# Second layer of a decoder kernel: masked attention reordered, rounding of the last weights moved, and the last feed-forward in twelve one-tile units

## The chip, the cores and the metric

The kernel runs on the 8 cores of one Trainium2 chip. Each core has four of the 32 sequences and its own copy of all weights, and no core waits for another. The metric is the device time in microseconds (us) of the slowest core. The engines are TensorE (PE, with its weight loads shown as PEld), VectorE (DVE), ScalarE (ACT), GpSimd (POOL) and SyncE (SP), which here only issues transfers.

## The reference, cut to what matters

```python
x = x + _L0_attn_ref(_layernorm(x), ...)     # attention with ternary weights
x = x + _L0_xattn_ref(_layernorm(x), ctx_512, ctx_512)
x = x + _L0_ffn_ref(_layernorm(x), ...)      # 64 experts and a shared one
x = x + _L1_attn_ref(_layernorm(x), ...)     # masked (causal) attention, 16 heads of 16
x = x + _L1_xattn_ref(_layernorm(x), ...)    # latent attention to ctx_512
x = x + _L1_ffn_ref(_layernorm(x), ...)      # below
return x

def _L1_ffn_ref(x, gate_w, up_w, down_w, gate_scale, up_scale, down_scale):
    def _quantized_matmul(x, w, scale):
        wq = w.astype(jnp.float8_e4m3fn).astype(x.dtype)
        y = jnp.einsum('bsi,io->bso', x, wq)
        return y * scale
    gate = jax.nn.silu(_quantized_matmul(x, gate_w, gate_scale))
    up = _quantized_matmul(x, up_w, up_scale)
    return _quantized_matmul(gate * up, down_w, down_scale)
```

`x` is 32 sequences of 64 tokens and 256 channels; the last feed-forward has 768 hidden channels.

## The kernel before

A core has 256 tokens, kept as two tiles (`TILE`, index `u`) of 128 tokens by 256 channels. The program is written engine by engine; the order on each engine is the order of its code, and semaphores (`S....`) tie the engines together. The stages follow each other as in the reference.

**Expert loop.** The 66 half-width experts of the first layer are 33 pairs (`PAIRS`, index `p`). For each pair PE does twelve matmuls (`expert_in`, L603), one for the routing weights (L613; four narrower ones, L617, for the last pair) and six (`expert_out`, L629). ACT takes the silu (L1004), splits the weights of pair p+5 into a high float16 part and copies the hidden values to float16. DVE makes the hidden values (L1517, L1522) and the low part of the weights of pair p+5 (`split_lo`, L1235; `AHEAD` is 5, so the last five pairs have none). POOL makes the low part of the hidden values (L1180).

**Rounding.** The weights of the last feed-forward come as six chunks (`FCHUNKS`) of 128x768 float32 and are rounded to float8 steps by DVE: six instructions a chunk, "exponent" L1491, "step" L1495, "add" L1497, "subtract" L1499, "test" L1501, "guard" L1503. These 36 pieces stand in the list `ROUNDING`; `round_to(n)` issues those up to number n. Before the change the first twelve (exponent and step of every chunk) are issued in the expert loop, one each in pairs 19 to 30, and the other 24 at places of the second layer that the table `ROUND` names. `f_ready` counts the finished chunks; the four first hold the gate and up weights, the two last the down weights.

**Masked attention.** Per tile: transposed `x` times the projection (`causal_in`, L665), transposes of q and k (`causal_qkT`, L353), scores (L469) after a matmul that writes the mask, maximum and subtraction on DVE (`less_max`, L1224 and L1226), transposes and exponentials, `attend` (L479), output projection (L506). Its key operand is built by ACT and POOL.

**Latent attention** follows, with `latent_out` (L745) as its last matmuls. `latent_add` (L1585) adds their result to `x`.

**Last feed-forward.** `x` is normalised (statistics on DVE, the power -0.5 on POOL, L1127), transposed, and split in float16 high and low parts (`xT_hi`, `xT_lo`). Then come `FC` = 6 steps of 128 hidden channels for both tiles together: `ffn_in` (L772, eight matmuls of 256 columns), `ffn_silu` on ACT (L1104), `ffn_hidden` on DVE (L1598), high part on ACT, low part on DVE (L1606), `ffn_out` (L780, four matmuls). The outputs are scaled (L1609), added to `x` (L1612) and stored. `keep_warm` issues matmuls on zeros (L366, L369) where PE would wait.

## Time and profile before

| | |
|---|---|
| median of 3 runs | 227.51 us (227.44 to 227.72) |
| profiled execution | 228.33 us |
| its span, first to last instruction, slowest core | 226.4 us |
| spans of the other seven cores | 223.7 to 224.8 us |
| granted TensorE clock | 0.999 to 1.000 |
| busy, PE / DVE / ACT / POOL | 202.5 / 172.2 / 121.4 / 60.5 us |

The span is that of the slowest core; the profiled time has 1.9 us around it. Busy times are sums over stages with different limits, so which engine sets the pace has to be read stage by stage. All positions below are us from the start of the span. On the slowest core the expert loop ends at 156.5, the masked attention at about 182, the latent attention at about 210.

### The profile page before, as it was taken

What the parts mean: (1) busy time and instruction counts of PE and PEld (TensorE: products, weight loads), DVE (VectorE), ACT (ScalarE), POOL (GpSimd) and SP (SyncE); (2) the same over time, 40 slices, a digit from 0 to 9 for tenths busy, and PEclk for the clock granted to TensorE, in tenths of its full rate; (3) what the DMA queues carried; (4) which work ended last, traced back from release to release, by engine and by line L of the source; (5) the groups of instructions that cost most, each with busy time, mean ns of one, the idle gap of its engine ahead of it and who ended that gap; (6) DMA issues with size and microseconds to landing.
All of it is one profiled execution on the core that took longest, in us unless ns stands there. A gap on an engine that the chain in (4) does not pass through costs nothing.

```text
span 226.4 us, 4864 instructions; the slowest of 8 cores (223.7 to 226.4 us)
## 1 busy us (share of the span) xinstructions
PE 202.5 (89%) x1837; PEld 151.2 (67%) x1837; DVE 172.2 (76%) x388; ACT 121.4 (54%) x285; POOL 60.5 (27%) x89
## 2 busy tenths in 40 slices
PE   0179999999899897999999998898899999999993
PEld 0135778885357384888888886685456668888481
DVE  2598739888849689968898999985769943896464
ACT  2555386345494267898887775434275213364171
POOL 4106069001051303433444333332130010340100
PEclk9999999999999999999999999999999999999999
DMA  6999899941003505999999830000000000000001
GB/s 129 200 204 171 250 270 312 363 131 60 0 0 103 224 4 140 283 346 267 291 315 291 257 116 3 1 3 0 0 0 3 0 4 0 0 3 0 0 0 49
DMA packets 14392, 27.15 MB, mean 120 GB/s; under 512 B 2528, under 2 KB 7456, under 8 KB 13856
## 3 DMA queue, kind: packets, MB, share of 16 engines
q1 hardware_dynamic: 14080, 25.78, 40.0%
q10 hardware_dynamic: 288, 1.05, 1.4%
q8 instruction: 15, 0.25, 0.4%
q14 instruction: 9, 0.07, 0.1%
HBM read 26.56 MB, written 0.26 MB: 118 GB/s over the span
## 4 chain that ended last, share of the span: by engine, by line
PE 53%; DVE 24%; issue 8%; ACT 5%; DMA 4%; POOL 3%; SPq 1%; POOLq 0%; DVEq 0%; ACTq 0%
PE PS L603 11%; PE PS L629 6%; PE PS L353 5%; PE PS L366 5%; DMA wreg<-l0w_dram 4%; DVE wreg L1235 4%; PE PS L708 3%; PE PS L396 3%; PE PS L772 2%; PE PS L403 2%; PE PS L665 2%; PE PS L479 2%; DVE hid L1517 2%; DVE wreg L1491 2%; PE PS L716 2%
## 5 line engine op out<-in xcount | busy, mean ns | idle before, releaser
L603 PE MATMUL PS<-xT_hi,wreg 128*128 128x256 f16 x264 | 48.3, 273 | 0.0
L1180 POOL TENSOR_TENSOR hid<-hid 128x256 f16<-128x256 f32 x33 | 27.9, 846 | 50.1 <-ACT hid L796 50.1
L603 PE MATMUL PS<-xT_lo,wreg 128*128 128x256 f16 x132 | 36.0, 273 | 0.0
L366 PE MATMUL PS<-zeros 128*128 128x512 bf16 x113 | 33.8, 392 | 0.0
L1235 DVE SCALAR_TENSOR_TENSOR wreg<-stage,wreg 128x768 f16<-128x768 f32 x33 | 31.2, 950 | 0.0
L629 PE MATMUL PS<-wreg,hid 128*128 128x256 f16 x198 | 28.4, 273 | 2.9 <-POOL hid L1180 2.0
L603 PEld LDWEIGHTS PS<-xT_hi,wreg 128*128 128x128 f16 x264 | 25.8, 98 | 3.2 <-issue 0.2
L796 ACT ACTIVATE wreg<-stage 128x768 f16<-128x768 f32 x33 | 27.3, 835 | 0.1
L796 ACT ACTIVATE hid<-hid 128x256 f16<-128x256 f32 x37 | 15.4, 416 | 18.4 <-DVE hid L1522 17.2
L629 PEld LDWEIGHTS PS<-wreg,hid 128*128 128x128 f16 x198 | 17.9, 98 | 8.5 <-POOL hid L1180 4.7
L1224 DVE TENSOR_REDUCE st<-PS 128x8 f32<-128x512 f32 x16 | 11.0, 685 | 12.6 <-PE PS L469 6.4
L1517 DVE SCALAR_TENSOR_TENSOR hid<-PS,hid 128x256 f32<-128x256 f32 x33 | 13.8, 419 | 7.0 <-ACT hid L1004 6.8
L366 PEld LDWEIGHTS PS<-zeros 128*128 128x128 bf16 x113 | 11.2, 104 | 10.4 <-issue 4.2
L353 PE MATMUL PS<-cst,E 128*128 128x128 f32 x68 | 10.6, 286 | 8.3 <-ACT E L796 7.5
L1127 POOL TENSOR_TENSOR rstds<-rstds,nhalf 128x2 f32<-128x2 f32 x6 | 4.2, 696 | 48.5 <-DVE rstds L1216 48.5
L796 ACT ACTIVATE opT<-PS 128x256 f32<-128x256 f32 (+1 forms) x16 | 6.6, 436 | 16.2 <-PE PS L353 16.2
L353 PEld LDWEIGHTS PS<-cst,E 128*128 128x128 f32 x68 | 8.0, 145 | 10.9 <-DMA cst<-consts_dram 7.5
L1522 DVE TENSOR_TENSOR hid<-PS,hid 128x256 f32<-128x256 f32 x33 | 14.0, 424 | 1.1
L603 PEld LDWEIGHTS PS<-xT_lo,wreg 128*128 128x128 f16 x132 | 12.9, 98 | 1.5
L1004 ACT ACTIVATE hid<-PS 128x256 f32<-128x256 f32 x33 | 12.3, 374 | 1.9 <-PE PS L603 1.6
L1226 DVE TENSOR_TENSOR E<-PS,st 128x512 f32<-128x512 f32 x16 | 11.1, 692 | 0.6
L820 ACT ACTIVATE PT<-PS 128x512 f32<-128x512 f32 x12 | 6.8, 599 | 5.4 <-PE PS L353 5.4
(215 smaller groups left out, 393.1 us busy)
## 6 DMA issues: line engine op xcount, KB each, us to landing
stage<-experts_dram SPq DMA_DIRECT2D x33, 384.0 KB, 5.8
wreg<-ffn_w_dram SPq DMA_DIRECT2D x6, 384.0 KB, 6.0
wreg<-wq_dram SPq DMA_DIRECT2D x2, 1024.0 KB, 9.1
wreg<-woT_dram SPq DMA_DIRECT2D x2, 1024.0 KB, 15.8
wreg<-l0w_dram SPq DMA_DIRECT2D x4, 256.0 KB, 7.8
wreg<-wkcqT_dram SPq DMA_DIRECT2D x8, 128.0 KB, 5.1
kq<-picks_dram ACTq DMA_DIRECT2D x2, 512.0 KB, 7.1
wreg<-wqrT_dram SPq DMA_DIRECT2D x4, 192.0 KB, 6.8
```

The costliest lines, as they stand in the source:

```text
L353: last = pe.transpose(dst[:, k * P:(k + 1) * P], src, ident)
L366: pe.matmul(PS[:, bank, :].rearrange("p (a n) -> p a n", a=2), zeros[:].bitcast(BF16)[:, 0:P], rep(zeros[:].bitcast(BF16), 2), start=True, ...
L603: last = pe.matmul(ps_gu[s][:, TOK * h:TOK * h + TOK], w16[:, w + off:w + off + P], xT[:, c], start=(k == 0), stop=(k == 5))
L629: last = pe.matmul(acc[u], h[s][:, u * P:u * P + P], w16[:, w + off:w + off + D], start=(p == 0 and k == 0), stop=(p == PAIRS - 1 and k == ...
L796: return act.activation(o, i, ACT.Copy, **kw)
L1004: act.activation(b_sg[p % 2], ps_gu[p % GU][:, 0:TOK], ACT.Silu, scale=1.0 / WSCALE).then_inc(S.sg, 1)
L1180: pool.tensor_tensor(b_lo[p % 2], b_h[p % 2], b_hi[p % 2], ALU.subtract).then_inc(S.h_lo, 1)
L1224: o.step((u, h), dve.tensor_reduce(half(T[u].rmax, h), g16(half(ps, h), SEQ), AX.X, ALU.max))
L1226: dve.tensor_tensor(g16(half(E[u], h), SEQ), g16(half(ps, h), SEQ), b3(half(T[u].rmax, h), SEQ), ALU.subtract).then_inc(sub_done, 1)
L1235: dve.scalar_tensor_tensor(w16[:, w + WCOLS:w + 2 * WCOLS], stage[:, p % STAGES], WSCALE, w16[:, w:w + WCOLS], ALU.mult, ALU.subtract).the ...
L1517: r.step(s, dve.scalar_tensor_tensor(b_a[s], ps_gu[p % GU][:, TOK:2 * TOK], 1.0 / WSCALE, b_sg[s], ALU.mult, ALU.mult))
L1522: dve.tensor_tensor(b_h[s], ps_rw[s], b_a[s], ALU.mult).then_inc(S.h32, 1)
```

## The change

- The rounding list is now in chunk order (all six pieces of chunk 0, then of chunk 1 and so on). In the expert loop five pieces are issued, in the last five pairs, in place of twelve from pair 19 on; the other 31 go to the places of the new `ROUND`.
- Masked attention: tile 0's scores are issued before tile 1's transposes and its v projection; DVE takes tile 0's maxima between the two v copies; ACT copies tile 1's k and q apart; both `attend` follow the last transpose; fewer warm matmuls.
- Last feed-forward: tile 0 is added, normalised and transposed while PE still has the second half of tile 1's `latent_out`; then twelve units (`UNITS`: six steps for tile 0, six for tile 1) of 128 tokens by 128 channels, on four score banks and six buffers, three units ahead; the warm run of 20 is gone; tile 1's transposes stand ahead of unit 5, tile 0's scaled add after unit 7's low part.

```diff
-ROUNDING = [(what, c) for c in range(FCHUNKS) for what in ("exponent", "step")]
-ROUNDING += [(what, c) for c in range(FCHUNKS) for what in ("add", "subtract", "test", "guard")]
-ROUND = dict(xT=16, v=(20, 20), probs=23, y=26, q_xT=28, probs1=32, add=36)
+ROUNDING = [(what, c) for c in range(FCHUNKS) for what in ("exponent", "step", "add", "subtract", "test", "guard")]
+IN_FIRST = 2 * DC * FFN // WCOLS
+ROUND = dict(xT=10, v=(14, 14), probs=16, y=18, q_xT=26, probs1=32, stats0=33, norm0=35, add=36)
...
-WARM1 = dict(xT=24, qkv=2, scores=2, probs=4, y=3, yT=7, out=3, q_xT=20, q=3, lprobs=(2, 2, 0, 0), m_xT=20, ffn=5)
+WARM1 = dict(xT=24, qkv=2, scores=2, probs=(4, 4, 3, 0), yT=7, out=3, q_xT=20, q=3, lprobs=(2, 2, 0, 0), m_xT=20, ffn=5)
...
+UNITS = [(u, m) for u in TILE for m in range(FC)]
+UNIT_SLOTS = 6
+GU_SLOTS = 4
+UNITS_AHEAD = 3
+NEXT_TILE_AT = 5
...
+        unit = [hid[j // 2][:, 512 * (j % 2):512 * (j % 2) + 384] for j in range(UNIT_SLOTS)]
+        unit_gu = [PS[:, bank, 0:TOK] for bank in (4, 5, 1, 3)]
...
+            keep_warm(WARM1["qkv"], 5)
+            pe.wait_ge(S.a_xT, TILES + 1)
+            causal_in(0, 0, 2 * D, S.a_qkv_ps)
+            causal_in(0, 2 * D, 3 * D, S.c_v_ps)
+            causal_qkT(0)
+            pe.wait_ge(S.a_xT, TILES + 2)
+            causal_in(1, 0, 2 * D, S.a_qkv_ps)
+            causal_scores(0)
+            causal_qkT(1)
+            causal_in(1, 2 * D, 3 * D, S.c_v_ps)
+            keep_warm(WARM1["scores"], 5)
+            causal_scores(1)
             for u, h in HALVES:
-                if (u, h) == (1, 1):
-                    attend(0, 1, vbc, HD + 1)
-                keep_warm(WARM1["probs"], 5)
+                keep_warm(WARM1["probs"][2 * u + h], 5)
                 probs_T(u, h, S.a_sub, count(1, u, h), S.a_pt_ps)
-            keep_warm(WARM1["y"], 5)
+            attend(0, 1, vbc, HD + 1)
             attend(1, 1, vbc, HD + 1)
...
+            latent_out(1, 0)
+            ffn_T(0)
+            latent_out(1, 1)
+            keep_warm(WARM1["ffn"], 1)
             pe.wait_ge(S.b_done, TILES)
-            pe.wait_ge(S.f_ready, FCHUNKS)
-            for m in range(3):
-                ffn_in(m)
...
+            pe.wait_ge(S.f_ready, IN_FIRST)
+            for i in range(UNITS_AHEAD):
+                ffn_in(i)
+            for i in range(len(UNITS)):
+                if i + UNITS_AHEAD == NEXT_TILE_AT:
+                    ffn_T(1)
+                if i + UNITS_AHEAD < len(UNITS):
+                    ffn_in(i + UNITS_AHEAD)
+                if i == 0:
+                    pe.wait_ge(S.f_ready, FCHUNKS)
+                ffn_out(i)
...
+            for u in TILE:
+                pool.wait_ge(S.m_var, u + 2)
+                pool.tensor_tensor(rstds[:, u:u + 1], rstds[:, u:u + 1], nhalf[:, u:u + 1], ALU.pow).then_inc(S.m_rstd, 1)
...
-                if p > FFN_PAIR:
-                    round_to(min(p - FFN_PAIR, 2 * FCHUNKS))
+                if p >= PAIRS - AHEAD:
+                    round_to(p - (PAIRS - AHEAD) + 1)
...
+            ffn_moments(0)
+            round_to(ROUND["stats0"])
+            ffn_norm(0)
+            round_to(ROUND["norm0"])
+            ffn_xT_lo(0)
+            round_to(ROUND["add"])
+            ffn_moments(1)
+            ffn_hidden(0)
+            ffn_norm(1)
+            for i in range(len(UNITS)):
+                if i + 1 == NEXT_TILE_AT:
+                    ffn_xT_lo(1)
+                if i + 1 < len(UNITS):
+                    ffn_hidden(i + 1)
+                ffn_hidden_lo(i)
+                if i == FC + 1:
+                    ffn_add(0)
+            ffn_add(1)
```

The order on DVE in the expert loop, before, from pair 24 on: the low part of the weights (L1235) is followed by one rounding piece in each pair.

```order
L1235 SCALAR_TENSOR_TENSOR wreg<-stage,wreg 128x768
L1495 TENSOR_SCALAR wreg<-wreg 128x768
L1517 SCALAR_TENSOR_TENSOR hid<-PS,hid 128x256
L1522 TENSOR_TENSOR hid<-PS,hid 128x256
L1235 SCALAR_TENSOR_TENSOR wreg<-stage,wreg 128x768
L1491 TENSOR_SCALAR wreg<-wreg 128x768
```

The same engine at the end of the changed loop (where L1543 and L1548 are the two hidden-value instructions, L1517 to L1527 the pieces): the pieces stand only where no L1261 (the former L1235) is left.

```order
L1261 SCALAR_TENSOR_TENSOR wreg<-stage,wreg 128x768
L1543 SCALAR_TENSOR_TENSOR hid<-PS,hid 128x256
L1548 TENSOR_TENSOR hid<-PS,hid 128x256
L1517 TENSOR_SCALAR wreg<-wreg 128x768
L1543 SCALAR_TENSOR_TENSOR hid<-PS,hid 128x256
L1548 TENSOR_TENSOR hid<-PS,hid 128x256
L1521 TENSOR_SCALAR wreg<-wreg 128x768
```

What moved: no pair has both an L1235 and a piece any more.

DVE between the latent attention and the first unit, in the changed kernel, with the semaphores waited for (L1612 the add, L1617 to L1621 the statistics of one tile, L1245 the normalising, L1256 `xT_lo`, L1523 to L1529 the last pieces):

```order
L1612 TENSOR_TENSOR x<-x,PS 128x256 [waits l_o_ps]
L1617 BN_STATS st<-x 128x6 [waits l_done]
L1619 BN_AGGR moment<-st 128x2 [waits dve_own4]
L1621 TENSOR_SCALAR rstds<-moment 128x1 [waits dve_own4]
L1523 TENSOR_TENSOR wreg<-wreg 128x768 [waits dve_own5]
L1245 TENSOR_SCALAR xn<-x,moment,rstds 128x256 [waits m_rstd]
L1525 TENSOR_TENSOR fw<-wreg 128x768 [waits dve_own5]
L1527 TENSOR_SCALAR wreg<-fw 128x768 [waits dve_own5]
L1256 TENSOR_TENSOR xT_lo<-PS,xT_hi 128x2x128 [waits m_hi]
L1529 TENSOR_TENSOR fw<-fw,wreg 128x768 [waits dve_own5]
L1612 TENSOR_TENSOR x<-x,PS 128x256 [waits l_o_ps]
```

What moved: the normalising of tile 0 now stands ahead of tile 1's add, and a two-input piece (L1523) is issued while POOL has tile 0's power to do.

## Rows read from the trace of the kernel before

**Rows 1.** Timeline of DVE in the expert loop: start, us, engine, line, operation.

```profile
137.79 0.95 DVE L1235 SCALAR_TENSOR_TENSOR wreg<-stage,wreg 128x768 f16<-128x768 f32 x1
138.66 1.03 DVE L1495 TENSOR_SCALAR wreg<-wreg 128x768 f32<-128x768 f32 x1
...
140.39 0.95 DVE L1235 SCALAR_TENSOR_TENSOR wreg<-stage,wreg 128x768 f16<-128x768 f32 x1
...
148.20 0.55 DVE L1495 TENSOR_SCALAR wreg<-wreg 128x768 f32<-128x768 f32 x1
```

**Rows 2.** Timeline of PE in the expert loop.

```profile
119.78 0.27 PE L603 MATMUL PS<-xT_hi,wreg 128*128 128x256 f16 x1
...
132.22 0.27 PE L603 MATMUL PS<-xT_hi,wreg 128*128 128x256 f16 x1
...
136.72 0.39 PE L629 MATMUL PS<-wreg,hid 128*128 128x256 f16 x2 [0.34 <-POOL hid L1180]
...
151.84 0.27 PE L603 MATMUL PS<-xT_hi,wreg 128*128 128x256 f16 x1
```

**Rows 3.** Timeline of DVE in the masked attention.

```profile
168.94 0.69 DVE L1224 TENSOR_REDUCE st<-PS 128x8 f32<-128x512 f32 x1 [1.78 <-PE PS L469]
...
173.64 0.69 DVE L1226 TENSOR_TENSOR E<-PS,st 128x512 f32<-128x512 f32 x1
...
179.41 0.96 DVE L1499 TENSOR_TENSOR fw<-wreg 128x768 f16<-128x768 f32 x1
...
181.11 0.42 DVE L1558 TENSOR_TENSOR x<-x,PS 128x256 f32<-128x256 f32 x1
```

**Rows 4.** DVE's groups by line, 158 to 211 us: busy, mean ns.

```profile
L1497 DVE TENSOR_TENSOR wreg<-wreg 128x768 f32<-128x768 f32 x6 | 5.8, 960 | 0.0
...
L1503 DVE TENSOR_TENSOR fw<-fw,wreg 128x768 f16<-128x768 f16 x6 | 3.3, 557 | 0.2
...
L1501 DVE TENSOR_SCALAR wreg<-fw 128x768 f16<-128x768 f16 x6 | 2.2, 359 | 0.2
```

**Rows 5.** Timeline of DVE in the latent attention.

```profile
189.58 0.69 DVE L1224 TENSOR_REDUCE st<-PS 128x8 f32<-128x512 f32 x1 [4.69 <-PE PS L716]
...
204.60 0.42 DVE L1585 TENSOR_TENSOR x<-x,PS 128x256 f32<-128x256 f32 x1 [0.68 <-PE PS L745]
...
209.87 0.42 DVE L1585 TENSOR_TENSOR x<-x,PS 128x256 f32<-128x256 f32 x1 [1.55 <-PE PS L745]
```

**Rows 6.** Timeline of POOL in the second layer.

```profile
192.70 1.04 POOL L1193 TENSOR_TENSOR E<-E,st 128x512 f32<-128x512 f32 x1 [9.44 <-DVE st L1569]
...
199.37 2.76 POOL L1193 TENSOR_TENSOR E<-E,st 128x512 f32<-128x512 f32 x2 [2.62 <-DVE st L1569]
211.33 0.69 POOL L1127 TENSOR_TENSOR rstds<-rstds,nhalf 128x2 f32<-128x2 f32 x1 [9.20 <-DVE rstds L1216]
```

**Rows 7.** Chain that ended last, in order of time: start, us, what.

```profile
153.31 0.22 PE PS L617 x4
```

**Rows 8.** ACT's groups by line and shape, 160 to 226 us.

```profile
L796 ACT ACTIVATE values<-qkv 64x128 f32<-64x128 f32 x8 | 2.5, 310 | 0.1
...
L796 ACT ACTIVATE hid<-hid 128x256 f16<-128x256 f32 x4 | 1.6, 407 | 0.0
```

**Rows 9.** DVE's groups by line and shape, 211 to 226 us.

```profile
L1598 DVE SCALAR_TENSOR_TENSOR hid<-PS,fsc,hid 128x256 f32<-128x256 f32 x4 | 1.9, 484 | 2.4 <-ACT hid L1104 2.3
L1606 DVE TENSOR_TENSOR hid<-hid 128x256 f16<-128x256 f32 x4 | 1.7, 416 | 0.0
```

**Rows 10.** Timeline of DVE at the end.

```profile
222.72 0.76 DVE L1609 TENSOR_TENSOR E<-PS,dsc 128x256 f32<-128x256 f32 x2 [0.49 <-PE PS L780]
223.40 0.75 DVE L1612 TENSOR_TENSOR x<-x,E 128x256 f32<-128x256 f32 x2
```

**Rows 11.** Timeline of PE early in the program.

```profile
12.65 0.56 PE L433 MATMUL PS<-wsum,ones 128*128 128x3 f32 x2 [4.09 <-DVE wsum L1200]
...
13.94 2.29 PE L366 MATMUL PS<-zeros 128*128 128x512 bf16 x5
```

More of the change, by code:

```diff
@@ L1200, in magnitudes, with moments @@
                 return dve.tensor_reduce(wsum[:, m:m + 1], l0raw[:, m], AX.XY, ALU.add, apply_absolute_value=True)
-            def moments(o, var, n, after=None, update=None, between=None):
+            def moments(o, var, n, after=None, update=None):
                 for u in TILE:
@@ L1208, in moments @@
                     o.step(u, dve.bn_stats(T[u].bn, x[:, u]))
-                    if between is not None and u == 0:
-                        between()
                 for u in TILE:
@@ L1541, in _ @@
                 round_to(ROUND["v"][u])
-            for u, h in HALVES:
-                less_max(o, u, h, S.a_s_ps, count(1, u, h), S.a_sub)
+                less_max(o, 0, u, S.a_s_ps, count(1, 0, u), S.a_sub)
+            for h in range(2):
+                less_max(o, 1, h, S.a_s_ps, count(1, 1, h), S.a_sub)
             round_to(ROUND["probs"])
@@ L1585, in latent_add, with ffn_moments @@
                 dve.tensor_tensor(x[:, u], x[:, u], ps_y[u][:, 0:D], ALU.add).then_inc(S.l_done, 1)
-            moments(o, S.m_var, 0, S.l_done, latent_add, lambda: round_to(ROUND["add"]))
-            for u in TILE:
-                dve.wait_ge(S.m_rstd, 2)
+            def ffn_moments(u):
+                latent_add(u)
+                dve.wait_ge(S.l_done, u + 1)
+                o.step(u, dve.bn_stats(T[u].bn, x[:, u]))
+                o.mine(u)
+                o.step(u, dve.bn_aggr(moment[:, u], T[u].bn))
+                o.mine(u)
+                dve.tensor_scalar(rstds[:, u:u + 1], moment[:, u, 1:2], EPS, None, ALU.add).then_inc(S.m_var, 1)
@@ L1600, in _, with ffn_hidden @@
[L1600 to L1610 removed]
+            def ffn_hidden(i):
+                m, j = UNITS[i][1], i % UNIT_SLOTS
+                dve.wait_ge(S.f_sg, i + 1)
+                dve.scalar_tensor_tensor(u_h[j], unit_gu[i % GU_SLOTS][:, P:2 * P], fsc[:, FC + m:FC + m + 1], u_sg[j], ALU.mult, ALU.mult).then_inc(S.f_h32, 1)
@@ new lines, in _ @@
+            round_to(ROUND["stats0"])
[6 more added lines that the diff above has]
+            ffn_norm(1)
+            for i in range(len(UNITS)):
+                if i + 1 == NEXT_TILE_AT:
+                    ffn_xT_lo(1)
+                if i + 1 < len(UNITS):
+                    ffn_hidden(i + 1)
+                ffn_hidden_lo(i)
+                if i == FC + 1:
+                    ffn_add(0)
```

133 lines of the change are left out of this document (59 added, 74 removed).

## Prediction

> **What bounds the kernel now.** I read the busy shares first and then, because they average over stages with different limits, the timelines of DVE and PE one stage at a time. The change touches three places, and each has another limit.
>
> In the expert loop, DVE starts the low part of a pair's weights at 137.79 and the next pair's at 140.39, so a pair takes 2.60 us, and DVE has no gap in it: it does that part, a rounding piece of 1.03 us and the two hidden-value instructions [rows 1]. PE would be faster. It starts the twelve input matmuls of one pair at 119.78 and those of the pair six later at 132.22, which is 2.07 us a pair, back to back [rows 2]. So there is a stretch in which PE keeps its own pace although DVE already has pieces to do (PE had a lead), and then PE waits: at 136.72 it stands 0.34 us for the low part of the hidden values [rows 2]. In the masked attention the four maximum-and-subtract pairs on DVE are one unbroken run from 168.94 to 174.25 [rows 3], and DVE had been idle for 1.78 us ahead of it, waiting for scores. In the last feed-forward everything waits for the normalising: DVE gets tile 1's latent result at 209.87 [rows 5] and the last output matmul is done just before 222.72 [rows 10].
>
> **Term A, the expert loop.** The matmuls of the last pair start at 151.84 [rows 2]. Those at 132.22 are of the pair eight earlier. Without the pieces PE keeps 2.07 us a pair, so the last starts at 132.22 + 8 x 2.07 = 148.8: **3.0 us** are gained. It isn't more, since the twelve pieces (some 1.03 us each) were half hidden by PE's pace and its lead. The five pieces that stay are in the last five pairs, where DVE has no weight part of 0.95 us to do and an undisturbed piece takes 0.55 us [rows 1], the largest 0.96 us [rows 4]; a pair's DVE work is then at most 0.96 + 0.86 us, under 2.07, so they are covered by PE. If the cover failed in all of them, the loss would be about 5 x 0.3 = 1.5 us. If the loads of weights came late at the faster pace, A would shrink towards zero; the last FFN and expert loads are long done in this stretch, so I take 3.0, with 1.5 and 3.4 as ends.
>
> The same piece has two prices. It takes 1.03 us at 138.66 and 0.55 us at 148.20 [rows 1], and POOL's two-input instruction takes 1.04 us alone (192.70) but 2.76 us for two when DVE runs two-input pieces beside them (199.37) [rows 6]. This agrees with the Trainium skill (SBUF — State Buffer, the reading of its diagram): DVE's fast or two-input instructions and GpSimd's take one shared port pair as an exclusive lock, and the loser blocks for the whole instruction.
>
> **Term B, the masked attention.** In the new order tile 0's scores need only tile 0's transposes, which can follow its v projection at once. In the coordinates of before: transposes at 163.4, tile 1's q and k projection to 165.6 (it takes 1.7), mask and scores from there, first maximum at about 167.2 in place of 168.94 [rows 3]. DVE now also has the v copy of tile 1 (0.4) between, and tile 1's scores come late: its keys are built by ACT only after the transposes at 167.5, so its scores end near 170.6, and two maxima of 1.33 follow: the run ends at 173.3 in place of 174.25. Then `attend` comes 1.2 us earlier, since it was queued between the transposes before. Ahead of the output add, the pieces of before pushed the two adds: the piece at 179.41 ended at 180.3 and the second add started at 181.11 [rows 3]; now only two pieces of 0.36 and 0.56 [rows 4] stand there, and they end before PE's output does. Together **1.3 us**, with 0.4 (only half of the shift survives, or the warmer queue of PE is missed) and 2.0 as ends.
>
> **Term C, the displaced pieces.** Eight pieces now stand between the normalising and the first latent maximum: four of 0.59, two of 0.99, one of 0.40 and one of 0.56, counted start to start, about 5.3 us [rows 1, 4]. The room is the 4.69 us of idle time and the two pieces already there (0.36 + 0.56), 5.6 us [rows 5, 4]. POOL has nothing to do there, so the short price applies. They fit with 0.3 us to spare: **0**. If four of them took the 1.03 us of the expert loop, the maximum would be 1.6 us late; that is the far end. After the latent attention two more pieces come ahead of tile 0's add, 1.2 us against an idle time of 0.68 us [rows 5], so that add is 0.5 us late, which goes into D.
>
> **Term D, the last feed-forward.** I followed it instruction by instruction. Tile 0's add moves to 205.1 (from 204.60). Its statistics end at 206.5. POOL's power takes 0.69 us [rows 6], but DVE has started a piece of 0.96 us with two inputs just before. By the stretched rows of POOL I let the power end only some 0.5 us after the piece, near 207.9; without the collision it would be 207.3. So PE, which is done with the first half of tile 1's `latent_out` at 208.0, waits about 0.4 us for tile 0's transposes, does them in 0.25, and ends the second half at 210.5 instead of 209.84. Tile 1's add, statistics and power then run beside the first units instead of ahead of all: the first unit starts at 211.1, after the short warm run, where the first step started at 213.85 before.
>
> A unit's eight input matmuls have 128 columns. Four such float16 matmuls took 0.22 us [rows 7], 0.055 each, so a unit needs 0.44 and its two output matmuls 0.22, twelve units 7.9 us: the same as before, where 19 matmuls of a pair take 2.07 [rows 2], 0.109 each. ACT and DVE pay more in sum: a copy of 128 columns takes 310 ns where one of 256 takes 407 [rows 8], and DVE's two of 484 and 416 ns [rows 9] will shrink by 0.13 each (128 columns at the slope of rows 4: 960 ns for 768). I take 0.66 us a unit on ACT and 0.60 on DVE, which also has the normalising, the low part and the add in this stage (1.6 us): 8.8 us in all from 212.0, so at the earliest 220.8. PE waits at unit 0's output (DVE is in tile 1's statistics, about 1 us) and at tile 1's first unit (0.4 us, for its low part). I get the last low part at 221.6, the last output matmul at 221.8 and, with one scaled add in place of two (0.85 for 1.43 us [rows 10]), the end at 222.7 instead of 224.15, and one output transfer instead of two: **1.5 us**. Ends: 0.3, if the small instructions cost 0.1 us more each in a chain of twelve; 2.4, if DVE's 220.8 is reached.
>
> **Sum.** 3.0 + 1.3 + 0 + 1.5 = 5.8 us. The profiled execution is 228.33 us, with a span of 226.4; less 5.8 it would be 222.5, span 220.6. The median is 0.8 below that execution, so the same gain gives **221.7 us**. The slowest core lags the others ahead of the expert loop's last third, and its steps from there on are the ones I used.
>
> **The rivals.**
> 1. *A displaced piece becomes the wait* (C). The pieces that left the loop are put into gaps with 0.3 us to spare. For it: the gap is nearly full, and the 1.03 price exists. Against it: POOL is idle there. It would give 221.7 + 1.6 = 223.3 us.
> 2. *The units bring nothing* (D is 0). Twice as many instructions on ACT and DVE, each with a fixed part that rows 8 show (310 against 407 ns for half the columns), and PE's order blocks outputs behind inputs. 221.7 + 1.5 = 223.2 us. The Trainium skill (VectorE: DVE Perf Modes, the trn2 errata) states such a fixed cost per instruction with an SBUF source and advises large tiles; that speaks against the units, and the rows agree on its existence.
> 3. *The loop gains half* because another wait (ACT's silu queue or a late load) takes over from the pieces: A is 1.5, 223.2 us. Against it: the 2.07 us of PE ahead of the pieces, with everything else the same.
> 4. *More than the sum*: PE has its lead to the end, the mask part keeps its 1.7 us, DVE's bound is reached in D: about 219.8 us.
> 5. *Slower: PE's clock falls.* Early in the program PE stood 4.09 us and then five 512-column matmuls took 2.29 us, 0.43 each [rows 11], twice their time at 2.4 GHz, so that was the level of 1.2 GHz. The change takes warm matmuls out and puts waits of about 1 us between units. If the whole last stage ran at the lower level, its 7.9 us of matmuls would take 15.8; less some 1.5 us of waits that this fills, 6.4 us more: 228.1 us. It decides from 5.8 us of matmuls on that run at half rate. Against it: no wait that I work out is near 4 us.
>
> **How the numbers follow.** The forecast 0.50, rival 1 0.12, rival 2 0.12, rival 3 0.11, rival 4 0.10, rival 5 0.05. Two of rivals 1 to 3 together end at 224.8, still faster. The range of 219.9 to 224.2 us holds the forecast, the single rivals 1 to 3 and most of rival 4, and leaves out rival 5, the doubled ones and the edge of 4. A difference under 0.2% (0.45 us) can't be told from none here. Faster 0.93, same 0.02, slower 0.05.
>
> **What the changed profile would show.** A: PE's input matmuls at 2.07 us a pair to the end, DVE's five pieces short, and the last pair's start 3.0 us earlier relative to the pair eight before. B: the run of maxima starting 1.7 us earlier relative to the loop's end, but broken by a copy; `attend` twice in a row. C: DVE ending its eight pieces before the first latent maximum, and that maximum waiting for PE. D: POOL's power of tile 0 stretched over 0.69 us, PE waiting for tile 0's transposes under 0.5 us, units of 0.66 us on PE with a wait at the first output. I am wrong if a pair still takes more than 2.1 us near the end, if the latent maximum follows a piece without a gap, or if the units take more than 0.9 us each.

## The result and the profile after

The changed kernel takes **221.08 us** (median of 4 runs, 220.52 to 222.05), the kernel before 227.62 (4 runs, 227.44 to 227.74). The ratio is 0.9718, with a 95% interval of 0.9683 to 0.9753: 6.5 us faster, where 5.8 were forecast. A later, longer comparison (`e9_after_again` below) gave 0.9731 (0.9715 to 0.9746). In some executions the cores of one or both dies show a lower granted clock (0.94 to 0.95 in most of them) and the kernel takes some 7 us longer; all medians here leave these out, and as every execution of the kernel before on the chip of e1, e2, e4 and e5 was one of them, those four have no ratio. The profiled execution of the changed kernel is 221.14 us, its span 219.3 us on core 3, the other cores 217.7 to 219.2. The page's busy times:

```profile
PE 197.7 (90%) x1869; PEld 151.4 (69%) x1869; DVE 171.1 (78%) x401; ACT 124.8 (57%) x298; POOL 62.1 (28%) x90
```

DVE does 1.1 us less than before and ACT 3.4 more, so the 6.5 us are not work that left these two; they have to be looked for stage by stage.

Because the slowest core is not the same one in two executions, positions in two traces can't be subtracted. What can be compared are stage lengths between two events of one core. They turned out to be the same on all eight cores of every profiled run of one kernel, to 0.02 us about the value given, so I use them as the measure for everything below. The boundaries are these rows of DVE: the first addition of the expert loop's result, the second addition of the masked attention's result, the first latent maximum, and the end of the last addition. In the kernel before, the first boundary is this row (timeline of DVE, core 2: start, us, engine, line, operation, and in brackets the idle time ahead with what ended it); the others are in [rows 3, 5, 10]. The rows of PE under it are the last pair's routing matmuls and the first step of the last feed-forward.

```profile
156.52 0.42 DVE L1529 SCALAR_TENSOR_TENSOR x<-PS,x 128x256 f32<-128x256 f32 x1 [1.68 <-PE PS L629]
```
```profile
153.15 0.39 PE L617 MATMUL PS<-ident_h,rwt 128*128 128x128 f16 x4
...
213.85 0.38 PE L772 MATMUL PS<-xT_hi,fw 128*128 128x256 f16 x2
```

| us | before | after | gain | forecast |
|---|---|---|---|---|
| last pair's start from that of the pair eight earlier | 19.62 | 16.59 | 3.03 | 3.0 |
| last pair's routing matmuls to the loop's first addition | 3.37 | 3.18 | 0.19 | 0 |
| to the second addition of the masked attention ("mask") | 24.59 | 23.93 | 0.66 | 1.3 |
| to the first latent maximum ("latent") | 8.47 | 8.47 | 0 | 0 |
| to the end of the last addition ("last FFN") | 34.56 | 32.38 | 2.18 | 1.5 |
| sum | | | 6.06 | 5.8 |

**Expert loop after.** Timeline of PE, then of DVE, core 3. The lines have moved: L614 is the old L603, L628 the old L617, L1261 the old `split_lo` L1235, L1543 the old L1517.

```profile
131.23 0.27 PE L614 MATMUL PS<-xT_hi,wreg 128*128 128x256 f16 x1
...
147.82 0.27 PE L614 MATMUL PS<-xT_hi,wreg 128*128 128x256 f16 x1
...
149.13 0.39 PE L628 MATMUL PS<-ident_h,rwt 128*128 128x128 f16 x4
```
```profile
139.38 0.42 DVE L1543 SCALAR_TENSOR_TENSOR hid<-PS,hid 128x256 f32<-128x256 f32 x1 [0.33 <-ACT hid L1020]
...
144.33 0.55 DVE L1521 TENSOR_SCALAR wreg<-wreg 128x768 f32<-128x768 f32 x1
145.60 0.42 DVE L1543 SCALAR_TENSOR_TENSOR hid<-PS,hid 128x256 f32<-128x256 f32 x1 [0.72 <-ACT hid L1020]
```

The pairs are now 2.07 us apart to the very end on both engines (147.82 - 131.23 = 16.59 = 8 x 2.07), where DVE needed 2.60 before [rows 1]. DVE now has idle time in each of the last eight pairs: 0.33 us with the weight part, 0.72 with a rounding piece of 0.55. The pace is PE's.

**Masked attention after.** Timeline of DVE, POOL and PE, core 3. L1250 is the maximum, L1252 the subtraction, L1566 the v copy, L1157 POOL's half of the keys, L473 the mask's matmul, L480 the scores.

```profile
152.31 0.75 DVE L1555 SCALAR_TENSOR_TENSOR x<-PS,x 128x256 f32<-128x256 f32 x2 [1.41 <-PE PS L640]
...
161.09 1.28 DVE L1521 TENSOR_SCALAR wreg<-wreg 128x768 f32<-128x768 f32 x1
163.13 0.69 DVE L1250 TENSOR_REDUCE st<-PS 128x8 f32<-128x512 f32 x1 [0.77 <-PE PS L480]
...
164.60 0.42 DVE L1566 COPY qkv<-PS 128x256 f32<-128x256 f32 x1
...
166.82 0.69 DVE L1250 TENSOR_REDUCE st<-PS 128x8 f32<-128x512 f32 x1 [0.47 <-PE PS L480]
...
168.87 0.69 DVE L1252 TENSOR_TENSOR E<-PS,st 128x512 f32<-128x512 f32 x1
...
176.24 0.42 DVE L1585 TENSOR_TENSOR x<-x,PS 128x256 f32<-128x256 f32 x1 [0.31 <-PE PS L517]
```
```profile
160.51 1.43 POOL L1157 TENSOR_TENSOR kq<-opT,cst 128x512 f32<-128x512 f32 x1 [5.52 <-ACT opT L811]
164.19 1.04 POOL L1157 TENSOR_TENSOR kq<-opT,cst 128x512 f32<-128x512 f32 x1 [2.25 <-ACT opT L811]
```
```profile
165.17 0.59 PE L473 MATMUL PS<-mbias 64*128 64x512 bf16 x2 [0.39 <-DVE qkv L1566]
```

The first maximum stands 163.13 - 152.31 = 10.82 us after the loop's addition, where it stood at 168.94 - 156.52 = 12.42 [rows 3]: 1.60 us earlier, and the forecast was 1.7. But the run of maxima is broken twice, by the v copy and by 0.47 us of waiting for tile 1's scores, and it ends 168.87 + 0.69 - 152.31 = 17.25 after the addition (before 173.64 + 0.69 - 156.52 = 17.81). At its end 0.56 us are left of the 1.60.

Behind the maxima the order of PE matters. Last exponentials on ACT and both `attend` on PE, core 3, then the same before, core 2 (there the row of PE is tile 1's `attend` alone; tile 0's stood ahead of the last transposes):

```profile
170.31 0.60 ACT L835 ACTIVATE PT<-PS 128x512 f32<-128x512 f32 x1 [0.27 <-PE PS L364]
```
```profile
170.20 2.06 PE L490 MATMUL PS<-values,PT 128*64 128x34 f32 x64
```
```profile
175.79 0.60 ACT L820 ACTIVATE PT<-PS 128x512 f32<-128x512 f32 x1 [1.43 <-PE PS L353]
```
```profile
176.01 1.13 PE L479 MATMUL PS<-values,PT 128*64 128x34 f32 x32
```

The last exponentials start 170.31 - 152.31 = 18.00 us after the loop's addition, before 175.79 - 156.52 = 19.27: 1.27 us sooner. But both `attend`, 2.06 us, now have to follow, where one of 1.13 did before, and they end 170.20 + 2.06 - 152.31 = 19.95 after the addition, before 176.01 + 1.13 - 156.52 = 20.62: 0.67 us sooner. The second output addition comes 0.66 us sooner.

**Latent attention and last FFN after.** Timeline of DVE, POOL and PE, core 3. L1612 is the old `latent_add` L1585, L1222 the power of one tile (old L1127), L364 the transposes, L758 `latent_out`, L780 and L788 a unit's input and output matmuls.

```profile
184.71 0.69 DVE L1250 TENSOR_REDUCE st<-PS 128x8 f32<-128x512 f32 x1 [0.45 <-PE PS L729]
...
200.03 0.41 DVE L1612 TENSOR_TENSOR x<-x,PS 128x256 f32<-128x256 f32 x1
...
201.23 0.95 DVE L1523 TENSOR_TENSOR wreg<-wreg 128x768 f32<-128x768 f32 x1
202.62 0.41 DVE L1245 TENSOR_SCALAR xn<-x,moment,rstds 128x256 f32<-128x256 f32 x1 [0.44 <-POOL rstds L1222]
...
216.66 0.42 DVE L1644 TENSOR_TENSOR x<-x,E 128x256 f32<-128x256 f32 x1
```
```profile
201.39 1.19 POOL L1222 TENSOR_TENSOR rstds<-rstds,nhalf 128x1 f32<-128x1 f32 x1 [4.14 <-DVE rstds L1621]
206.66 0.55 POOL L1222 TENSOR_TENSOR rstds<-rstds,nhalf 128x1 f32<-128x1 f32 x1 [4.08 <-DVE rstds L1621]
```
```profile
201.25 1.98 PE L758 MATMUL PS<-N_w,kq 128*128 128x256 f32 x8
203.09 0.44 PE L364 MATMUL PS<-cst,xn 128*128 128x128 f32 x2
203.36 1.89 PE L758 MATMUL PS<-N_w,kq 128*128 128x256 f32 x8
...
205.63 0.28 PE L780 MATMUL PS<-xT_hi,fw 128*128 128x128 f16 x2
...
208.18 0.28 PE L788 MATMUL PS<-fw,hid 128*128 128x256 f16 x1 [0.39 <-DVE hid L1638]
...
211.31 0.38 PE L788 MATMUL PS<-fw,E 128*128 128x256 f16 x2
...
211.97 0.38 PE L788 MATMUL PS<-fw,E 128*128 128x256 f16 x2
...
214.43 0.75 PE L788 MATMUL PS<-fw,hid 128*128 128x256 f16 x3 [0.19 <-DVE hid L1638]
```

The last rounding piece ends 0.45 us before the first latent maximum, which waits for PE as before, so the displaced pieces are covered there. PE goes from tile 1's first `latent_out` half to tile 0's transposes without a gap. The first unit starts 205.63 - 184.71 = 20.92 us after the first latent maximum, the first step before at 213.85 - 189.58 = 24.27 [rows 5]: 3.35 us earlier. The units are 0.66 us apart (211.31 and 211.97), PE's own time for them. From the first one to the end it is 11.46 us, before 10.30; with tile 1's normalising taken out of this stretch again (`e5_units_alone`) it is 10.47.

### The profile page after: what moved, and what is told of

Its sections match the earlier page's. It is cut to its first block, busy times and chain, and to the rows that moved or that the text cites. A ratio compares the mean times of both kernels' runs of the same rounds, so it can differ in the third digit from the quotient of the medians.

```text
span 219.3 us, 4959 instructions; the slowest of 8 cores (217.7 to 219.3 us)
## 1 busy us (share of the span) xinstructions
PE 197.7 (90%) x1869; PEld 151.4 (69%) x1869; DVE 171.1 (78%) x401; ACT 124.8 (57%) x298; POOL 62.1 (28%) x90
## 4 chain that ended last, share of the span: by engine, by line
PE 61%; DVE 20%; ACT 5%; issue 4%; DMA 4%; POOL 3%; SPq 1%; POOLq 0%; DVEq 0%; ACTq 0%
PE PS L614 18%; PE PS L640 9%; PE PS L364 4%; DMA wreg<-l0w_dram 4%; PE PS L377 4%; PE PS L721 3%; PE PS L407 3%; PE PS L414 2%; PE PS L676 2%; PE PS L490 2%; PE PS L480 2%; PE PS L729 2%; PE PS L400 2%; PE PS L517 2%; DVE E L1252 2%
## 5 line engine op out<-in xcount | busy, mean ns | idle before, releaser
L614 PE MATMUL PS<-xT_hi,wreg 128*128 128x256 f16 x264 | 48.3, 273 | 0.0
L614 PE MATMUL PS<-xT_lo,wreg 128*128 128x256 f16 x132 | 36.0, 273 | 0.0
L1261 DVE SCALAR_TENSOR_TENSOR wreg<-stage,wreg 128x768 f16<-128x768 f32 x33 | 31.1, 949 | 0.0
L377 PE MATMUL PS<-zeros 128*128 128x512 bf16 x97 | 29.5, 393 | 0.0
L640 PE MATMUL PS<-wreg,hid 128*128 128x256 f16 x198 | 27.2, 273 | 0.9 <-ACT hid L811 0.5
L614 PEld LDWEIGHTS PS<-xT_hi,wreg 128*128 128x128 f16 x264 | 25.8, 98 | 3.1 <-issue 0.2
L811 ACT ACTIVATE hid<-hid 128x256 f16<-128x256 f32 (+1 forms) x41 | 16.2, 395 | 12.3 <-DVE hid L1548 11.4
L1543 DVE SCALAR_TENSOR_TENSOR hid<-PS,hid 128x256 f32<-128x256 f32 x33 | 13.9, 422 | 10.5 <-ACT hid L1020 10.3
L640 PEld LDWEIGHTS PS<-wreg,hid 128*128 128x128 f16 x198 | 19.0, 98 | 4.1 <-POOL hid L1206 1.0
L364 PE MATMUL PS<-cst,E 128*128 128x128 f32 x68 | 10.6, 287 | 8.9 <-ACT E L811 7.9
L1250 DVE TENSOR_REDUCE st<-PS 128x8 f32<-128x512 f32 x16 | 11.0, 685 | 7.6 <-PE PS L480 5.6
L377 PEld LDWEIGHTS PS<-zeros 128*128 128x128 bf16 x97 | 9.7, 105 | 9.0 <-issue 3.8
L364 PEld LDWEIGHTS PS<-cst,E 128*128 128x128 f32 x68 | 8.0, 145 | 11.2 <-DMA cst<-consts_dram 7.8
L1548 DVE TENSOR_TENSOR hid<-PS,hid 128x256 f32<-128x256 f32 x33 | 14.0, 424 | 1.1
L1153 POOL TENSOR_TENSOR rstds<-rstds,nhalf 128x2 f32<-128x2 f32 x5 | 3.5, 698 | 38.3 <-DVE rstds L1242 38.3
L614 PEld LDWEIGHTS PS<-xT_lo,wreg 128*128 128x128 f16 x132 | 12.9, 98 | 1.5
L1252 DVE TENSOR_TENSOR E<-PS,st 128x512 f32<-128x512 f32 x16 | 11.1, 691 | 0.5
L624 PE MATMUL PS<-rwT,kq 128*128 128x256 f16 x32 | 8.6, 273 | 1.0 <-DVE hid L1548 1.0
```

The source lines that it names most:

```text
L364: last = pe.transpose(dst[:, k * P:(k + 1) * P], src, ident)
L377: pe.matmul(PS[:, bank, :].rearrange("p (a n) -> p a n", a=2), zeros[:].bitcast(BF16)[:, 0:P], rep(zeros[:].bitcast(BF16), 2), start=True, ...
L614: last = pe.matmul(ps_gu[s][:, TOK * h:TOK * h + TOK], w16[:, w + off:w + off + P], xT[:, c], start=(k == 0), stop=(k == 5))
L640: last = pe.matmul(acc[u], h[s][:, u * P:u * P + P], w16[:, w + off:w + off + D], start=(p == 0 and k == 0), stop=(p == PAIRS - 1 and k == ...
L811: return act.activation(o, i, ACT.Copy, **kw)
L1250: o.step((u, h), dve.tensor_reduce(half(T[u].rmax, h), g16(half(ps, h), SEQ), AX.X, ALU.max))
```

## The experiments

Each kernel is the one before or the changed one with the edit shown. The first four ran on one chip; they have no ratio, and their stage lengths are set against the ones above. The next four had one run each on a second chip (before 227.60 us there). The last three were timed together on a third, with 4 to 5 runs each.

| kernel | us | mask | latent | last FFN |
|---|---|---|---|---|
| before | 227.62 | 24.59 | 8.47 | 34.56 |
| changed | 221.08 | 23.93 | 8.47 | 32.38 |
| e1_rounding | 224.6 | 24.59 | 8.47 | 34.56 |
| e2_round_mask | 224.28 | 23.92 | 8.47 | 34.56 |
| e4_gap_over | 222.85 | 23.92 | 9.92 | 32.08 |
| e5_units_alone | 223.03 | 23.92 | 8.47 | 34.10 |
| e3_free_port | 222.4 | 23.92 | 8.47 | 32.44 |
| e6_split_add | 220.87 | 23.92 | 8.47 | 32.15 |
| e7_next3 | 221.11 | 23.93 | 8.47 | 32.17 |
| e8_all | 221.09 | 23.93 | 8.47 | 31.94 |
| e9_after_again | 221.61 | 23.93 | 8.47 | 32.38 |
| e10_low_first | 220.05 | 23.92 | 8.47 | 31.57 |
| e11_rounding_again | 224.1 | 24.59 | 8.47 | 34.55 |

**e1_rounding.** The kernel before with the new rounding list alone.

```diff
-ROUND = dict(xT=16, v=(20, 20), probs=23, y=26, q_xT=28, probs1=32, add=36)
+ROUND = dict(xT=10, v=(14, 14), probs=16, y=18, q_xT=26, probs1=32, add=36)
...
-                if p > FFN_PAIR:
-                    round_to(min(p - FFN_PAIR, 2 * FCHUNKS))
+                if p >= PAIRS - AHEAD:
+                    round_to(p - (PAIRS - AHEAD) + 1)
```

> The kernel before with the rounding pieces alone moved (five in the last five pairs, the others at the new places; attention and last feed-forward as before). Theory (the loop becomes PE's again, the displaced pieces fit into gaps): the last pair's routing matmuls start 3.0 us earlier relative to the pair eight before, the end of the loop follows 3.2 us (3.37 us, now 3.18, from them to the add), and nothing is given back: 224.4 us, ratio 0.986. Rival (the pieces cost their time wherever they stand): seven pieces of 0.55 to 1 us come back in the second layer, some 4 us against 3.2, so 227 to 228 us, ratio near 1.00.

224.6 us (4 runs, 224.43 to 224.67), and none of the three stages of the second layer changed. The list alone is half of the whole gain, and nothing is given back. It also answers a step of term B. With it, only two short pieces stand ahead of the two output additions, and both additions wait for PE (timeline of DVE, core 3), yet the stage is as long as before: the pieces of before had not pushed the second addition.

```profile
174.57 0.56 DVE L1502 TENSOR_TENSOR fw<-fw,wreg 128x768 f16<-128x768 f16 x1
176.15 0.42 DVE L1557 TENSOR_TENSOR x<-x,PS 128x256 f32<-128x256 f32 x1 [1.01 <-PE PS L505]
...
177.34 0.42 DVE L1557 TENSOR_TENSOR x<-x,PS 128x256 f32<-128x256 f32 x1 [0.31 <-PE PS L505]
```

**e2_round_mask.** The same with the new order of the masked attention. Only the first part of PE's code is shown; the order of the two `attend`, the orders on ACT and DVE and the shorter warm runs are those of the changed kernel too.

```diff
+            causal_in(0, 0, 2 * D, S.a_qkv_ps)
+            causal_in(0, 2 * D, 3 * D, S.c_v_ps)
+            causal_qkT(0)
+            pe.wait_ge(S.a_xT, TILES + 2)
+            causal_in(1, 0, 2 * D, S.a_qkv_ps)
+            causal_scores(0)
+            causal_qkT(1)
+            causal_in(1, 2 * D, 3 * D, S.c_v_ps)
+            keep_warm(WARM1["scores"], 5)
+            causal_scores(1)
```

> The changed kernel with the last feed-forward of before (rounding and masked attention as changed). Theory from the two traces: the masked attention is worth 0.7 us over the run with the rounding alone, the feed-forward 2.2 us, so 223.7 us, ratio 0.983, and 2.6 us slower than the changed kernel. Rival (my forecast's sizes): attention 1.3 and feed-forward 1.5, so 223.1 us. In the trace: from the end of the loop to the last statistics of the attention 0.7 us less than before, the first step of the feed-forward 24.3 us after the first latent maximum, as before.

224.28 us (223.63 to 224.78). The mask stage is 23.92 and all others are as in e1: the reordering is worth 0.67 us on every core, half of what I had forecast. The time is 0.6 us above the 223.7 expected. The times of e1 and e2 alone, 0.3 us apart with overlapping spreads, could not have told 0.7 from nothing.

**e4_gap_over.** The changed kernel with two more pieces in the gap ahead of the first latent maximum, so that the 0.45 us to spare there are overdrawn.

```diff
-ROUND = dict(xT=10, v=(14, 14), probs=16, y=18, q_xT=26, probs1=32, stats0=33, norm0=35, add=36)
+ROUND = dict(xT=10, v=(14, 14), probs=16, y=18, q_xT=28, probs1=32, stats0=33, norm0=35, add=36)
```

> The changed kernel with ten rounding pieces instead of eight ahead of the first latent maximum (the add and subtract of chunk 4, 1.98 us) and two fewer behind the latent attention. Theory (the gap has 0.45 us left, and the maxima set the pace of the latent attention): the first maximum 1.5 us later, following the last piece without idle time; 0.5 us comes back as tile 0's add is no longer late, but tile 1's add is PE's, so the whole is 1.5 us slower than the changed kernel: 222.6 us. Rival (DVE has slack behind the first maximum and catches up): the same time as the changed kernel within 0.3 us.

222.85 us (222.19 to 223.64). The first latent maximum comes 1.45 us later, and the last FFN stage is 0.30 shorter, so 1.15 us net and not 1.5. PE shows why (timeline of PE and of DVE, core 3, whose first latent maximum is at 185.34): it has a stock of queued work while DVE is late, and its only wait in the latent attention, at the last scores, is 1.09 us.

```profile
190.94 1.09 PE L729 MATMUL PS<-kvd,kq 128*64 128x128 f32 x16 [1.09 <-ACT kq L811]
```
```profile
200.12 0.42 DVE L1612 TENSOR_TENSOR x<-x,PS 128x256 f32<-128x256 f32 x1 [1.51 <-PE PS L758]
```

So rival 1 was a real mechanism with the right place, and 0.45 us of idle time is what kept it away. The second row also shows the other half of term C: with those pieces gone from behind the latent attention, tile 0's addition waits 1.51 us for PE, where it had none in the changed kernel, and comes 0.53 us sooner after the maximum (14.79 us against 15.32; it was 15.02 in the kernel before).

**e5_units_alone.** The changed kernel with the twelve units but both tiles normalised together, after the second half of tile 1's `latent_out` (PE's part of the edit; ACT and DVE have both tiles together in the same way).

```diff
             latent_out(1, 0)
-            ffn_T(0)
             latent_out(1, 1)
+            keep_warm(WARM1["m_xT"], 5)
+            ffn_T(0)
+            ffn_T(1)
             keep_warm(WARM1["ffn"], 1)
```

> The changed kernel with the twelve units, but both tiles normalised together as before the change: all of latent_out, then the warm run of 20, then both tiles' transposes, then the units. Theory (the gain of the feed-forward is the early start alone; units cost what steps cost): the first unit starts 24.3 us after the first latent maximum instead of 20.9, the units take 0.66 us each, the end is as in the second run of this call or up to 0.3 us earlier, since only one scaled add is behind the last matmul: 223.5 us. Rival (the small units themselves save, by a shorter chain through silu, hidden, high and low): 222.7 us or less. Rival (twice the instructions cost): 224.5 us or more.

223.03 us (222.26 to 223.32); the last FFN takes 34.10, between the two theories. Of the 2.18 us of this stage 0.46 come without the early start, and 1.72 with it. The stage can be cut further (timeline of PE and of DVE, core 3, whose first latent maximum is at 184.84 and whose last addition ends at 218.94):

```profile
207.65 0.44 PE L364 MATMUL PS<-cst,xn 128*128 128x128 f32 x2 [0.18 <-DVE xn L1244]
...
208.47 0.27 PE L780 MATMUL PS<-xT_hi,fw 128*128 128x128 f16 x2
```
```profile
218.05 0.42 DVE L1641 TENSOR_TENSOR E<-PS,dsc 128x256 f32<-128x256 f32 x1 [0.38 <-PE PS L788]
```

The first unit starts 23.63 us after the maximum, where 24.3 was expected: 0.64 earlier than before. From there to the end it is 10.47 us, 0.17 longer than the six wide steps took. In this the shorter tail helps: from the scaling of the last output to the end it is now 218.94 - 218.05 = 0.89 us, where two outputs took 224.15 - 222.72 = 1.43 [rows 10]. Up to that scaling the units take 9.58 us and the steps took 8.87 (222.72 - 213.85). The twelve narrow units are thus 0.71 us slower as such, and 0.54 comes back behind them. Rival 2 was right on them, and wrong on what they make possible: a unit of one tile can start while the other tile isn't there yet.

**e3_free_port.** The changed kernel without the rounding piece that runs beside POOL's power of tile 0.

```diff
-ROUND = dict(xT=10, v=(14, 14), probs=16, y=18, q_xT=26, probs1=32, stats0=33, norm0=35, add=36)
+ROUND = dict(xT=10, v=(14, 14), probs=16, y=18, q_xT=26, probs1=32, stats0=32, norm0=35, add=36)
```

> The changed kernel with no rounding piece between tile 0's statistics and its normalising (the piece stands behind it). Theory (DVE's two-input piece holds what POOL's power needs, but PE had no use for the time): POOL's power takes 0.55 us as tile 1's does, instead of 1.19; the normalising starts 0.6 us earlier; PE, busy with latent_out until 203.1 in the changed kernel's trace, starts the transposes no earlier; the piece comes back ahead of tile 1's add, which starts 0.3 us later, so from the first latent maximum to the end 32.4 to 32.7 us against 32.38. Rival (the stretched power is on the path, as I had it in the forecast with 0.4 us of waiting): 32.0 us.

The stage is 32.44 us, 0.06 longer (one run, 222.4 us). POOL's power takes 0.55 us instead of 1.19 (timeline of POOL, core 1), so the collision that I had counted is real. But PE does not start the transposes sooner: they still follow the first `latent_out` half without a gap (timeline of PE, core 1), and the piece has to be done later.

```profile
202.57 0.55 POOL L1222 TENSOR_TENSOR rstds<-rstds,nhalf 128x1 f32<-128x1 f32 x1 [4.14 <-DVE rstds L1621]
```
```profile
202.44 1.98 PE L758 MATMUL PS<-N_w,kq 128*128 128x256 f32 x8
204.25 0.38 PE L364 MATMUL PS<-cst,xn 128*128 128x128 f32 x2
```

**e6_split_add, e7_next3, e8_all.** Three edits of the last stage's small waits: tile 0's scaled add cut into its two instructions, placed after different units; tile 1's transposes ahead of unit 3; both together, with a shorter warm run.

```diff
-                if i == FC + 1:
-                    ffn_add(0)
+                if i == FC:
+                    ffn_scale(0)
+                if i == FC + 2:
+                    ffn_add(0)
...
-NEXT_TILE_AT = 5
+NEXT_TILE_AT = 3
...
-WARM1 = dict(xT=24, qkv=2, scores=2, probs=(4, 4, 3, 0), yT=7, out=3, q_xT=20, q=3, lprobs=(2, 2, 0, 0), m_xT=20, ffn=5)
+WARM1 = dict(xT=24, qkv=2, scores=2, probs=(4, 4, 3, 0), yT=7, out=3, q_xT=20, q=3, lprobs=(2, 2, 0, 0), m_xT=20, ffn=1)
```

> The changed kernel with tile 0's scaled add split: the scaling behind unit 6's low part, the adding behind unit 8's, instead of both behind unit 7's. Theory (in the second half PE paces the units at 0.665 us; DVE has 0.2 us to spare in each, so a block of 0.8 us breaks the row and two of 0.4 don't): PE's wait of 0.3 us at unit 8's output is gone, 32.1 us from the first latent maximum to the end against 32.38. Rival (ACT, which has 0.57 us of work a unit and a wait on DVE, sets the end anyway): 32.3 to 32.4.

> The changed kernel with tile 1's transposes ahead of unit 3 instead of unit 5. Theory (PE stands 0.39 us at unit 0's output and 0.26 us at tile 1's first unit for its low part; the transposes, 0.22 us, can go into the first of these and the second wait disappears): 32.0 us from the first latent maximum to the end against 32.38. Rival (DVE and ACT do tile 1's split among the first units, their chain gets longer by 0.4 us each just where PE waits for unit 0 to 2): no gain or a loss of up to 0.3 us.

> Both of the last two edits, and the warm run ahead of the first unit cut from two and a half matmuls of 512 columns to a half (0.54 to 0.11 us). Theory: the gains add, and the shorter warm run gives nothing, since DVE is in tile 1's statistics when the first silu is done: 31.7 us from the first latent maximum to the end against 32.38. Rival (the warm run is on the path): 31.3 us. Rival (PE's matmuls slow down without it): 33 us or more, with 128-column matmuls at 0.107 instead of 0.055 us.

The cut add gives 0.23 us (32.15, where I expected 32.1). PE's wait of 0.19 us at 214.43 is gone from unit 8's output; one of 0.18 now stands at unit 9's, 0.2 us later. Earlier transposes give 0.21 (32.17, where I expected 32.0), and both together 0.44 (31.94, expected 31.7). What was missing is one wait, of 0.58 us in e7 and of 1.01 in e8: ahead of unit 3 the transposes come before tile 1 is normalised, and PE's order holds everything behind them (timeline of PE, e7 and then e8). The shorter warm run gave nothing: PE is done with it 0.43 us earlier and waits the 0.43 longer.

```profile
208.01 0.44 PE L364 MATMUL PS<-cst,xn 128*128 128x128 f32 x2 [0.58 <-DVE xn L1245]
```
```profile
208.13 0.44 PE L364 MATMUL PS<-cst,xn 128*128 128x128 f32 x2 [1.01 <-DVE xn L1245]
```

The time of e8 (221.09) doesn't show its 0.44 us; a single execution scatters by more (220.52 to 222.05 for the changed kernel).

**e9_after_again, e10_low_first, e11_rounding_again.** The changed kernel again, e1 again, and the best version that the rows point to: the cut add, transposes ahead of unit 4, and this on DVE.

```diff
             ffn_hidden(0)
             ffn_norm(1)
+            ffn_hidden_lo(0)
             for i in range(len(UNITS)):
                 if i + 1 == NEXT_TILE_AT:
                     ffn_xT_lo(1)
                 if i + 1 < len(UNITS):
                     ffn_hidden(i + 1)
-                ffn_hidden_lo(i)
+                if i:
+                    ffn_hidden_lo(i)
```

> The changed kernel as it is, timed beside the next two kernels and the kernel before. Theory (the gain is made of stage gains that are the same on every core and in every run: 3.22 us in the expert loop and at its end, 0.66 in the masked attention, 2.18 in the last feed-forward, together 6.06, and what remains of the 6.54 between the medians is the start of the loop, which differs by core and run): 221.1 us, ratio 0.971 to 0.974 to the kernel before, and the stage lengths again 23.93, 8.47 and 32.38 us on each core. Rival (the remaining 0.5 us is a part of the gain that the stages miss): the same ratio, but with stages that differ from those of the first run by more than 0.05 us.

> Tile 0's scaled add cut in two as before (scale after unit 6's low part, add after unit 8's), tile 1's transposes ahead of unit 4 instead of 5, and unit 0's low part on DVE ahead of unit 1's hidden values. Theory (what is left in the last feed-forward is PE waiting for unit 0's low part, 0.39 us, and for tile 1's normalised x when its transposes come too early): unit 0's output finds its low part at about 207.9 in place of 208.2, tile 1's transposes follow at 208.1 without a wait, and first latent maximum to end is 31.8 us (31.7 to 31.9), against 32.38 for the changed kernel, 32.15 with the cut add alone and 31.94 with transposes ahead of unit 3; time 0.5 us under the changed kernel. Rival (unit 1's hidden values, now 0.2 us later, become the wait, so that PE loses at unit 1's output what it wins at unit 0's): 32.1 us, 0.25 us under the changed kernel.

> The kernel before with the new rounding list alone: five pieces in the last five pairs in place of twelve from pair 19 on, the other places as in the changed kernel as far as the code before allows. Theory (each piece in the loop cost its time on DVE, and nothing of it is given back): 224.4 us, ratio 0.985 to 0.988, half of the whole gain, with stages 24.59, 8.47 and 34.56 us as before. Rival (the displaced pieces cost something in the second layer after all): ratio above 0.989 and a stage longer by over 0.3 us.

Before is 227.87 us here (9 runs, 227.56 to 228.24). The changed kernel takes 221.61 (5 runs), ratio 0.9731 (0.9715 to 0.9746), and its stages repeat to 0.02 us. e11 takes 224.1 (4 runs, 223.72 to 224.41), ratio 0.9835 (0.9818 to 0.9853), a little better than expected, again with the second layer unchanged. e10 takes **220.05 us** (4 runs, 219.85 to 220.67), ratio 0.9662 (0.9645 to 0.9679): it beats both kernels. Its last stage is 31.57 us, better than the 31.8 expected (timeline of PE, core 5):

```profile
207.94 0.68 PE L788 MATMUL PS<-fw,hid 128*128 128x256 f16 x2
208.45 0.38 PE L364 MATMUL PS<-cst,xn 128*128 128x128 f32 x2
...
209.12 0.43 PE L788 MATMUL PS<-fw,hid 128*128 128x256 f16 x2
```

No wait is listed at unit 0's output, the transposes or unit 1's output; two matmuls of the first row spread over 0.68 us, so a short one is left inside it. The 0.81 us of the stage are shown; e6 had 0.23 of them, and how the rest divides between the place of the transposes and that of the low part was not run. The medians differ by 1.56, and where the other 0.75 come from is not: the last pair's routing matmuls start at 148.48 us on average over the cores in e9's profiled execution and at 148.72 in e10's, which is the wrong direction.

## Why the prediction was right, point by point

221.7 us were forecast, 221.08 measured, inside the range, by the likeliest case. By steps:

- **Term A, 3.0 us: right.** 3.03 measured, by the stated mechanism: the piece's 1.03 us were on DVE's path, PE's 2.07 us a pair took over, and the five short pieces are covered. e1 and e11 show it alone. I missed 0.19 us at the loop's end, where the last pair's result also comes sooner (3.18 for 3.37 us after the routing matmuls).
- **Term B, 1.3 us: mis-sized, 0.66 measured.** The first step was right (1.60 us for the forecast 1.7). Three later ones failed. "Its scores end near 170.6" put the third maximum 14.1 us after the loop's addition, and it is at 166.82 - 152.31 = 14.5, so the run of maxima ends 0.56 us sooner and not 0.95. The trace names a wait that I had not counted: tile 1's mask matmul writes where tile 1's v projection stood, so it stands 0.39 us until DVE has copied it (165.17). The scores behind it, at 165.69, also need the last of ACT's keys, which end at 165.38 (the row below), so without the wait they could be at most 0.3 us earlier. No kernel took this wait away, so its share is read and not shown. "`attend` comes 1.2 us earlier" is 0.67: the last exponentials are 1.27 us sooner, but tile 0's `attend` now stands between them and the end of tile 1's. A kernel with another place for it was not run. And for the pieces that "pushed the two adds" I credited the last 0.1 us of the 1.3; e1 takes those pieces away and gains nothing.

```profile
164.88 0.50 ACT L811 ACTIVATE kq<-opT,cst 128x256 f32<-128x256 f32 x1
```

- **Term C, 0: right,** with 0.45 us to spare against the forecast 0.3. e4 shows the far end: two more pieces and the stage is 1.45 us longer, of which 1.15 stay. Tile 0's latent addition was to be 0.5 us late for the pieces ahead of it; it is 0.30 late (15.32 us after the maximum, before 15.02).
- **Term D, 1.5 us: mis-sized, 2.18 measured.** The failed step is the one in which "the power ends near 207.9" and PE "waits about 0.4 us for tile 0's transposes". The collision is there, and PE is ready when I said: 18.4 us after the first latent maximum (203.09 - 184.71). But three small times were each set too long: tile 0's addition by 0.2 us, its statistics by 0.1, and the power behind the piece by 0.1. So the power ends 17.87 us after the maximum, where I had 18.3, and the normalising at 18.32, just ahead of PE. In e3, with the power short, the transposes start 1.81 us after the row of the `latent_out` half before them, here 1.84; a wait of 0.03 us at most is left of my 0.4. The second half of `latent_out` also takes 1.73 us (203.36 to the warm run's start at 205.09), where I had 1.85. So the first unit starts 3.35 us earlier, where I had 2.75. From there on I had 11.6 us to the end, and it is 11.46.
- **The Trainium skill** (SBUF — State Buffer, the reading of its diagram) calls DVE's and GpSimd's share of the port pair an exclusive lock. The trace agrees for the power: the piece that started 0.16 us earlier ends at 202.18, and the power 0.40 us later. My sentence that the lock makes the term 0.5 us smaller does not hold: with the lock gone, the stage is not shorter.
- **Rivals.** 1 and 3 did not occur. 2 holds for the units as such (0.71 us slower up to the last scaling, 0.17 with the shorter tail) and not for the stage. Of 4 one part came, the larger D, and another not, the mask. 5: the granted clock was 0.996 to 1.000 on all cores, and the units kept 0.66 us each.

The errors of B (0.6 too much) and D (0.7 too little) cancelled; the total is closer than its terms. The stages' 6.06 us also differ from the medians' 6.54 and 6.26. The rest is in the loop's start, which differs from core to core and run to run: in the profiled executions PE starts the first pair at 77.94 to 80.70 us on the eight cores before, and at 78.19 to 79.70 in the changed kernel. On the slowest core that is 1.0 us earlier after the change, which with the 6.06 makes the 7.1 us between the two spans; in the mean of the cores it is 0.3 us later. So these rows give no sign that the rest is a gain of the change. What makes the start move stays open.

## What to carry to other kernels

Measure stages between two events of the same core: here they repeat to 0.02 us where the changed kernel's time scatters by 1.5 us, so that an effect of 0.2 us is seen in one execution. Narrower steps are not faster in themselves; they pay where a part of the input is ready before the rest, and their worth is read from how much earlier the first one starts, less what the narrower steps cost. When steps are moved past each other, list for each what its output buffer held last (the wait of 0.39 us in the reordered attention was one for a buffer, not for data), and what the moved step now stands in front of (tile 0's `attend`).
